# Maxima of the second cross attention taken in pairs of slices over both spare PSUM banks

**Profile.** The page is one execution under the profiler, slowest core; times in us unless marked ns, Lnnn a source line. Parts: engine busy times, 40 slices in busy tenths (PEclk is TensorE's granted clock), DMA queues, the critical chain, the costliest instruction groups (busy, mean ns, idle before and its releaser), DMA issues.

```text
span 673.6 us, 13777 instructions
## 1 busy us (share of the span) xinstructions
PE 616.6 (92%) x5701; PEld 381.4 (57%) x5701; DVE 519.6 (77%) x844; ACT 410.2 (61%) x515; POOL 68.8 (10%) x80
## 2 busy tenths in 40 slices
PE   7989999999698689998999999999999999888997
PEld 4535566666475343555666666666666666544443
DVE  6777888862557849799898989889898955166997
ACT  2637777884212635666777777777777788612553
POOL 5577000000100000000000000000000000830000
PEclk9988999999899889999999999999999999999999
DMA  9552000001400000000000000000000000800000
GB/s 183 122 146 65 1 2 1 2 1 54 112 1 0 1 0 1 1 1 2 1 2 1 2 1 2 1 2 1 2 1 2 1 2 20 264 1 0 1 1 16
DMA packets 26041, 17.23 MB, mean 26 GB/s; under 512 B 14188, under 2 KB 23852, under 8 KB 25964
## 3 DMA queue, kind: packets, MB, share of 16 engines
q1 hardware_dynamic: 25686, 16.14, 9.6%
q10 hardware_dynamic: 287, 0.15, 0.1%
HBM read 16.01 MB, written 0.26 MB: 24 GB/s over the span
## 4 chain that ended last, share of the span: by engine, by line
PE 62%; DVE 21%; issue 5%; ACT 4%; POOL 3%; DMA 3%; SPq 1%; POOLq 0%; DVEq 0%; ACTq 0%
PE PS L351 7%; PE PS L352 7%; PE PS L353 7%; PE PS L326 6%; DVE Pl L545 6%; PE PS L366 5%; PE PS L370 5%; PE PS L368 5%; PE PS L937 4%; DVE mx L553 3%; POOL ctxNl L782 2%; DVE pool L589 2%; DVE mx L434 1%; DVE Qh L558 1%; PE PS L1688 1%
## 5 line engine op out<-in xcount | busy, mean ns | idle before, releaser
L545 DVE TENSOR_TENSOR Pl<-pool,Ph 128x1024 f16<-128x1024 f32 (+1 forms) x136 | 166.8, 1227 | 31.5 <-ACT Ph L499 30.9
L553 DVE TENSOR_REDUCE mx<-PS 128x1 f32<-128x401 f32 (+1 forms) x272 | 152.6, 580 | 36.8 <-PE PS L326 35.1
L490 ACT ACTIVATE pool<-PS 128x1024 f32<-128x1024 f32 (+1 forms) x136 | 139.1, 1023 | 59.7 <-PE PS L353 57.2
L499 ACT ACTIVATE Ph<-pool 128x1024 f16<-128x1024 f32 (+1 forms) x136 | 143.7, 1057 | 45.0 <-PE PS L370 43.3
L366 PE MATMUL PS<-ctxNh,Ph 128*128 128x97 f16 (+1 forms) x1088 | 158.2, 206 | 11.7 <-DVE pool L589 7.5
L370 PE MATMUL PS<-ctxNh,Pl 128*128 128x97 f16 (+1 forms) x1088 | 158.0, 207 | 0.0
L368 PE MATMUL PS<-ctxNl,Ph 128*128 128x96 f16 (+1 forms) x1088 | 157.6, 205 | 0.0
L366 PEld LDWEIGHTS PS<-ctxNh,Ph 128*128 128x128 f16 (+1 forms) x1088 | 105.9, 97 | 34.0 <-issue 11.5
L368 PEld LDWEIGHTS PS<-ctxNl,Ph 128*128 128x128 f16 (+1 forms) x1088 | 105.7, 97 | 13.5
L370 PEld LDWEIGHTS PS<-ctxNh,Pl 128*128 128x128 f16 (+1 forms) x1088 | 105.6, 97 | 0.0
L351 PE MATMUL PS<-Qh,ctxTh 104*128 104x512 f16 (+3 forms) x272 | 104.3, 383 | 0.1
(11 more groups left out here) (259 smaller groups left out, 782.9 us busy)
## 6 DMA issues: line engine op xcount, KB each, us to landing
pool<-in_ctx_dram SPq DMA_DIRECT2D x8, 432.0 KB, 3.7
ctxTh<-in_L_ffn_w_dram SPq DMA_DIRECT2D x12, 256.0 KB, 5.6
pool<-in_ctx_dram SPq DMA_DIRECT2D x8, 144.0 KB
pool<-in_L_xattn_Wq_dram SPq DMA_DIRECT2D x2, 512.0 KB, 4.9
pool<-in_L_xattn_Wo_dram SPq DMA_DIRECT2D x2, 512.0 KB, 9.2
ctxTl<-in_L_ffn_w_dram SPq DMA_DIRECT2D x4, 256.0 KB, 5.9
pool<-in_L_xattn_Wkv_dram SPq DMA_DIRECT2D x2, 384.0 KB, 8.2
ch<-in_ch_dram SPq DMA_DIRECT2D x1, 536.0 KB
```

The lines of the kernel that those rows point to most:

```text
L490: nc.scalar.activation(P32[0:n, at], PS[0:n, at], ACT.Exp).then_inc(t.sem("exp"), 1)
L499: nc.scalar.activation(Ph[0:n, at], P32[0:n, at], ACT.Copy).then_inc(t.sem("p_high"), 1)
L545: nc.vector.tensor_tensor(Pl[0:n, at], P32[0:n, at], Ph[0:n, at], ALU.subtract).then_inc(t.sem("p_low"), 1)
L553: nc.vector.tensor_reduce(mx[:, b % 2, k:k + 1], o[:, 0:t.slices[k % t.ns][1]], X, ALU.max)\
```

**Old kernel.**

| what | number |
|---|---|
| time, median of 3 runs | 677.67 us (676.43 to 679.26) |
| profiled execution, its own time | 675.4 us, span 673.6 us |
| busy over the span | PE 92%, DVE 77%, ACT 61%, GpSimd 10% |
| 300 to 500 us, in x1: PE and DVE busy of 200 us | 193.8 and 179.1 us |
| start to start of back-to-back PE products, 512, 401 and 97 columns | 0.22, 0.17 and 0.043 us |
| a step without maxima (last sequence, between two L490) | 2.35 us |
| PE stretch of one "rows" event, three transposes, to the next product | 0.39 us |
| ScalarE L776, starts for experts 0 to 4 | 573.92, 576.36, 578.35, 579.92, 581.51 us |

**Reference program.**

```python
# B=8 sequences of 64 rows; 16 heads x 64 rows = 1024 query rows a sequence, 1601 keys, 96 context channels
x = x + xattn0(layernorm(x), ctx)      # masked
x = x + linear_attn(layernorm(x))
x = x + quantised_ffn(layernorm(x))
# x1:
sim  = einsum('bhid,bhjd->bhij', q, k) * scale
attn = softmax(sim, axis=-1)
x = x + (einsum('bhij,bhjd->bhid', attn, v) -> [b, n, h*d]) @ Wo + bo
x = x + laplacian_attn(layernorm(x))
x = x + experts(layernorm(x))          # 8 experts and an overflow one, D=128, H=512
```

**Modification.** For x1 alone, a maximum event now covers two slices: TensorE writes one to bank 6 and one to bank 7, and one VectorE instruction reduces both into two columns. A step has room for two such events and not three or four single ones: the first between the score halves, the second in the middle of the output products. VectorE does the first event, then the low part of the next chunk, then the second. "Rows" and shift events keep one bank. Each kind of event has its own pair of semaphores, and an event waits for the last user of each bank it takes. Semaphores are merged elsewhere: the loads of the experts count on four semaphores and not nine, so that experts 1 and 2 are waited for together, and so are 3 to 5 and 6 to 8; two waits in the linear attention and two in the feed-forward layer share one.

```diff
                     room = [g for g in range(begin, end + 1) for _ in range(self.room(g, end - begin + 1))]
-                    for u in range(self.units):
-                        self.events[room[u * len(room) // self.units]].append(("max", nb, u))
+                    count = self.units // 2 if self.paired else self.units
+                    for u in range(count):
+                        self.events[room[u * len(room) // count]].append(("max", nb, u))
                 for b in range(B):
                     for half in range(2):
...
                 self.place = {e: k for k, e in enumerate(every)}
+                if self.paired:
+                    kinds, last = {"max": 0, "shift": 0, "rows": 0}, {}
+                    self.count, self.earlier = {}, {}
+                    for e in every:
+                        kinds[e[0]] += 1
+                        self.count[e] = kinds[e[0]]
+                        held = {"max": (0, 1), "shift": (0,), "rows": (e[2],)}[e[0]]
+                        self.earlier[e] = sorted({last[r] for r in held if r in last})
+                        for r in held:
+                            last[r] = e
 
             def room(self, g, steps):
 
                 if self.tail:
                     return 1
+                if self.paired:
+                    return 1 if g % self.n in (0, self.n - 4) and g else 2
                 if g % self.n == self.n - 4 or g and g % self.n == 0:
                     return 1
                 return 3 if steps == self.n else 4
...
@@ -298,19 +312,27 @@
 
             def written(self, e):
                 k = self.place[e]
+                if self.paired:
+                    return self.sem(f"{e[0]}_written"), self.count[e]
                 return self.sem(f"misc{k % 2}_written"), k // 2 + 1
 
             def free(self, e):
                 k = self.place[e]
+                if self.paired:
+                    return self.sem(f"{e[0]}_free"), self.count[e]
                 return self.sem(f"misc{k % 2}_free"), k // 2 + 1
 
             def bank(self, e):
+                if self.paired:
+                    return MISC[e[2] if e[0] == "rows" else 0]
                 return MISC[self.place[e] % 2]
 
             def last_max(self, nb):
 
+                if self.paired:
+                    return [self.free(("max", nb, self.units // 2 - 1))]
                 at = [self.place["max", nb, u] for u in range(self.units)]
-                return [max(k for k in at if k % 2 == r) // 2 + 1 for r in range(2)]
+                return [(self.sem(f"misc{r}_free"), max(k for k in at if k % 2 == r) // 2 + 1) for r in range(2)]
 
 
         def pe_misc(pe, t, e):
...
             free, count = t.free(e)
-            if count > 1:
+            if t.paired:
+                for other in t.earlier[e]:
+                    pe.wait_ge(*t.free(other))
+            elif count > 1:
                 pe.wait_ge(free, count - 1)
-            if what == "max":
+            if what == "max" and t.paired:
+                j = k // 2
+                for s in range(2):
+                    k0, n = t.slices[k % 2 * 2 + s]
+                    ins = nc.tensor.matmul(MISC[s][:, 0:n], Qh[0:CD, b * ROWS + j * P:b * ROWS + (j + 1) * P],
+                                           ctxTh[0:CD, b * KPAD + k0:b * KPAD + k0 + n], start=True, stop=True)
+            elif what == "max":
                 j, s = divmod(k, t.ns)
                 k0, n = t.slices[s]
...
                 pe_scores(pe, t, ahead, 1).then_inc(t.sem("scores"), 1)
-            for e in events[1:2]:
+            for e in events[1:1 if t.paired else 2]:
                 pe_misc(pe, t, e)
             pe.wait_ge(t.sem("p_high"), g + 1)
             pe.wait_ge(t.sem("p_low"), g + 1)
             if i == 0 and b:
                 pe.wait_ge(t.sem("normed"), b)
             pe_out(pe, t, g, range(0, 4))
-            for e in events[2:3]:
+            for e in events[1 if t.paired else 2:2 if t.paired else 3]:
                 pe_misc(pe, t, e)
             pe_out(pe, t, g, range(4, BLOCKS)).then_inc(t.sem("out"), 1)
-            for e in events[3:]:
+            for e in events[2 if t.paired else 3:]:
                 pe_misc(pe, t, e)
 
...
             o = t.bank(e)
-            if what == "max":
+            if what == "max" and t.paired:
+                src = PS[:, 6 * HALF:8 * HALF].rearrange("p (s k) -> p s k", s=2)[:, :, 0:t.slices[0][1]]
+                nc.vector.tensor_reduce(mx[:, b % 2, 2 * k:2 * k + 2], src, X, ALU.max).then_inc(t.free(e)[0], 1)
+                if k == t.units // 2 - 1:
+                    dve_round(dve, t, b)
+            elif what == "max":
                 nc.vector.tensor_reduce(mx[:, b % 2, k:k + 1], o[:, 0:t.slices[k % t.ns][1]], X, ALU.max)\
                     .then_inc(t.free(e)[0], 1)
...
                 events = [e for e in t.events[g] if e[0] in ("max", "shift")]
-                for e in events[0:2]:
+                for e in events[0:1 if t.paired else 2]:
                     dve_misc(dve, t, e)
                 if g + 1 < B * t.n:
                     dve_low(dve, t, g + 1)
-                for e in events[2:]:
+                for e in events[1 if t.paired else 2:]:
                     dve_misc(dve, t, e)
             dve_norm(dve, t, B - 1)
 
...
 
+        def ex_landed(e):
+
+            k = (0, 1, 1, 2, 2, 2, 3, 3, 3)[e]
+            return f"ex{k}", 32 * min(k + 1, 3)
+
         def act_experts(act, e0, e1):
 
             act.wait_ge(sem("x1_out"), B * NCH)
             for e in range(e0, e1):
-                act.wait_ge(sem(f"ex{e}"), 32)
+                act.wait_ge(sem(ex_landed(e)[0]), ex_landed(e)[1])
                 nc.scalar.activation(whigh[e], wraw32[e], ACT.Copy).then_inc(sem("w_high"), 1)
 
         def pool_experts(pool, e0, e1):
...
                 f1, f2 = (a[f1][e], a[f2][e]) if e < EXPERTS else (a[f1], a[f2])
-                sp.dma_start(wraw32[e][:, 0:HID], f1).then_inc(sem(f"ex{e}"), 16)
+                sp.dma_start(wraw32[e][:, 0:HID], f1).then_inc(sem(ex_landed(e)[0]), 16)
                 sp.dma_start(wraw32[e][:, HID:EW].rearrange("p (c n) -> p c n", c=HC),
-                             f2.rearrange("(c p) n -> p c n", p=P)).then_inc(sem(f"ex{e}"), 16)
+                             f2.rearrange("(c p) n -> p c n", p=P)).then_inc(sem(ex_landed(e)[0]), 16)
             sp.wait_ge(sem("x_sum"), 7)
             sp.dma_start(out.rearrange("b s d -> (b s) d").rearrange("(t p) d -> p t d", p=P), xs[:, :, :])\
```

More of the change, by code:

```diff
@@ L261, in __init__ @@
                 self.parts = 1 if self.tail else 2
+                self.paired = name == "x1"
                 self.krows = KM if mask == "keys" else KS
@@ L568, in dve_round @@
             else:
-                for r, count in enumerate(t.last_max(nb)):
-                    dve.wait_ge(t.sem(f"misc{r}_free"), count)
+                for read, count in t.last_max(nb):
+                    dve.wait_ge(read, count)
             src = mx[:, nb % 2, 0:BLOCKS]
@@ L1283, in _ @@
             for odd in range(2):
-                dve.wait_ge(sem("kv"), odd + 1)
+                dve.wait_ge(sem("ks"), odd + 1)
                 src = bank(odd).rearrange("p (b n) -> p b n", b=4)
                 nc.vector.tensor_tensor(kvm[:, odd:B:2, :], src, blk.unsqueeze(1).to_broadcast([P, 4, P]), ALU.mult)
-                dve.wait_ge(sem("ks"), odd + 1)
                 src = bank(2 + odd)[:, 0:4].unsqueeze(2).to_broadcast([P, 4, P])
@@ L1312, in _ @@
             for c in range(2 * FC):
-                dve.wait_ge(sem("fg" if c < FC else "fu"), c % FC + 1)
+                dve.wait_ge(sem("fg"), c + 1)
                 ins = nc.vector.tensor_reduce(gmx[:, c:c + 1], bank(c), X, ALU.max, apply_absolute_value=True)
@@ L1557, in _ @@
                 for t in range(TILES):
-                    ins = nc.tensor.matmul(bank(odd)[:, t * P:(t + 1) * P], kk[r, t, :], vv[r, t, :],
-                                           start=True, stop=True)
-                ins.then_inc(sem("kv"), 1)
+                    nc.tensor.matmul(bank(odd)[:, t * P:(t + 1) * P], kk[r, t, :], vv[r, t, :],
+                                     start=True, stop=True)
                 for t in range(TILES):
@@ L1608, in _ @@
             for k in range(3):
-                nc.tensor.matmul(bank(3 + k), ffT[:, 3 + k, :], yT[:, :], start=True, stop=True).then_inc(sem("fu"), 1)
+                nc.tensor.matmul(bank(3 + k), ffT[:, 3 + k, :], yT[:, :], start=True, stop=True).then_inc(sem("fg"), 1)
             pe_scales(pe, 2, 2)
```

**Outcome.** The edit cost 2.6% of the run time.

The kernel after takes 694.69 us (median of 4 runs, 691.64 to 695.79) against 677.05 us before (4 runs, 674.33 to 679.26): a ratio of 1.0255, 95% interval 1.0203 to 1.0307. The profiled execution has a span of 694.0 us against 673.6 us.

The account below looks back on a forecast made before the run. TensorE, busy 193.8 of 200 us, was taken to bound x1. Added stalls of 10 us and 2.5 us plus 2 to 2.6 us for experts sum to 15 us; less a quarter, 689 us, 678 to 697 in 8 cases of 10.

Parts of the forecast that it names:

- TensorE sets the pace in x1 and loses no work: In x1, TensorE is busy 193.8 of 200 us, stalls only 1.5 us a sequence, and the change takes no product from it.
- What one read for two slices saves VectorE is off the path: In x1, a pair takes VectorE about 0.99 us against 1.05 for two single slices; nearly all this saving is off the path.
- Three stalls of 0.55 us and 0.8 us behind the shift event, 1.7 us net in each of six later sequences: In x1, TensorE waits for both banks: 3.2 us of stalls a sequence for 1.5 before, 10 us over six sequences.
- the 0.65 us that the sum left there: At the norm in x1, 0.65 us of stall was to remain within the 3.2 us of stalls a sequence.
- 2.5 us more in the first sequence: In x1's first sequence, with 16 pairs in nine steps, the stalls add about 2.5 us.
- 2 to 2.6 us for the merged expert loads: On GpSimd's chain over the expert weights, expert 1 waits for expert 2 and 3 for 5: 2 to 2.6 us more.
- A quarter taken off for overlap: On the whole sum of 15 us, a quarter is taken off, as the new stalls may overlap with old ones.
- The way to 674 us: Strongest way to not slower: stalls absorbed, x1 gains 6 us, experts take 2.5 back, 674 us; chance of faster 0.12.

**Why the prediction was right.**

It forecast 689 us (678 to 697) and slower with a chance of 0.76; the kernel takes 694.69 us, so the slowdown is 17.6 us by the medians and not the 11 forecast. The main cause of the slowdown is the handover of two banks at once in x1. A maximum event now needs both spare banks, written in one place and announced together, so where one pair follows closely on another, TensorE can't refill while VectorE reads, and VectorE stands while TensorE refills; in a step with two pairs VectorE needs 0.91, 0.91 and 1.13 us start to start and stands 0.61 us for the refill, some 3.6 us where TensorE has 3.03 us of work. The five steady sequences took 40.35 us each for their maxima where single slices took 38.34: 10.0 us, and x1 as a whole 13.4 us more. With VectorE's paired read shortened from 0.99 to 0.57 us, everything else the same, a sequence took 37.44 us and the kernel 673.44 us against 675.64 before; with single slices put back and all merged semaphores kept, a sequence took 38.34 us and the kernel 683.14 us against 678.34. It is neither the wide read nor the release of both banks at one time: with two single reads, each freeing its own bank, a sequence still took 40.37 us, since TensorE's second slice waited for the second read and VectorE began only with both slices there. Whether announcing each slice alone would help was not tried. The Trainium skill, PSUM — Partial Sum Buffer, section "Summary: rules for kernel authors", tells one to aim a matmul at a different bank than the one being read, and to guard by bank with semaphores. No run here aimed a matmul at a bank being read; with both banks tied to one event there was no other to aim at, and where a step with two pairs met the next, TensorE stood for 0.5 us and VectorE for 0.6.

Step by step:

- **TensorE sets the pace in x1 and loses no work.** Right. With VectorE's read shortened, a step with two pairs and the next took 5.71 us, against 5.72 as summed from the durations of TensorE's products before.
- **What one read for two slices saves VectorE is off the path.** Right. A pair is read in 0.99 and not 1.05 us, and x1 is longer.
- **Three stalls of 0.55 us and 0.8 us behind the shift event, 1.7 us net in each of six later sequences.** The mechanism was right, and so was its timing: TensorE wanted both banks 0.65 us into the next step and got them at the end of VectorE's second read. A step with two pairs lost 0.6 us with the step behind it; around the shift it was 0.5 us. The net was 2.0 us in five sequences and 1.1 in the sixth. TensorE's wait for the norm at the end of a sequence shrank as forecast, further than to the 0.65 us that the sum left there (between 300 and 560 us, from 5.5 us in seven waits to 1.1 in six).
- **2.5 us more in the first sequence.** Right: 41.24 us from its first score product to the next sequence's, where 38.85 had passed before. All of x1 became 13.4 us longer, where the terms make 12.5.
- **2 to 2.6 us for the merged expert loads.** This is the step that was mis-sized: 5.8 us between the two traces, 5.7 with single slices and the merge, 4.8 by the medians of that run. The step followed only GpSimd's chain of subtractions, which ended 3.3 us later. The path that it left out is longer: ScalarE copies the last rows behind expert 4's weights, which now wait for those of expert 5, so the copies started 3.3 us later after the last exponential, TensorE stood 4.44 us, and the 24 head products behind them ran at a granted clock (the share of full speed that TensorE's clock is given) of 0.50 to 0.52 and took 5.46 and not 2.92 us. GpSimd then stood 2.62 us for their result. The size varies from trace to trace: in two other kernels with pairs and merge the stretch was 4.0 and 4.1 us longer than before, and with separate semaphores and the pairs it was still 2.9 us longer, as the weights landed later there.
- **A quarter taken off for overlap.** Not borne out. The terms added up to 15 us and the medians lie 17.6 us apart, so taking off 3.7 us widened the miss. In the two traces x1 and the stretch behind it lost 13.4 and 5.8 us one after the other, and neither was taken back later. That this makes 19.2 us and the medians 17.6 is within the spread of single executions, up to 5 us.

The way to 674 us that the forecast named asked that the stalls be absorbed. They were not. Reordering didn't absorb them either: with both pairs written and read ahead, a sequence stayed at 40.33 us, since the refill then stood between the two pairs; with only VectorE's second read moved ahead of its low part it was 39.91 us, and TensorE waited for the low part instead. These two orders had been expected at 38.7 and 38.6 us. The stall is hardly a matter of place within the step: when VectorE's work and the refills it stands for are longer than TensorE's step, another order mostly chooses where to wait.

**What to carry to other kernels.**

Two buffers used as one are one buffer: before joining two reads into one instruction, compare what the instruction saves (here 0.06 us a pair) with the refill that no longer overlaps a read (0.61 us where two pairs meet). Add up, for the fullest step, the reader's work and the refills it must stand for; if that is more than the writer's step, another order in the step mostly moves the wait. And before merging the semaphores of several loads, follow every consumer in that engine's queue behind the first wait, not only the one that waits by name.

**What the runs showed that was not expected.**

- A wait of 4.44 us on TensorE cost another 2.5 us behind it. The granted clock was at 0.52 when the head products began, the level of 1.2 GHz, and they took 5.46 and not 2.92 us; in the runs that stood 2.47, 3.79, 3.92, 4.14, 4.30 and 4.76 us they took 4.50, 4.32, 4.24, 4.54, 5.46 and 5.27 us, so the loss doesn't grow evenly with the wait; with 1.17 us, before, they took 2.92 at full clock. With TensorE kept at work through the wait they took 2.92 us. The Trainium skill, TensorE: Matmul & The Clock Gate, section "Part 1: The HAM clock gate", says that the clock is passed at half rate, 1.2 GHz, when the engine has been idle. The trace agrees: TensorE did nothing from 597 us on, and the granted clock was 0.52 from 600 us.
- Filling the wait with idle products won 2.7 us behind x1, and 1.2 of them went again later: the granted clock was 0.84 and 0.83 in the 10.5 us behind the head products. That the idle products caused this is not shown, as a run without them, with both pairs written and read ahead, lost 1.3 us in the same stretch (84.7 and not 83.4 us) with the clock at 0.51 twice.
- The expert weights don't land evenly: between the roundings of experts 1 and 2 lay 2.0 us in the trace before and 3.1 in the one with pairs and separate semaphores, where each expert's weights are waited for alone as before.
